# Decoder layer on one core: where the first stage normalises, masks and forms its gate complement

## The edit

- The two normalisations (`on`, `x1`; four instructions in a step) leave VectorE. VectorE forms nb = -mean * rstd in one small instruction in the same place; ScalarE applies rstd * a + nb as an Identity activation, `x1` between the logarithm and the exponential of the gates, `on` after that exponential.
- 1 - f (`kk`, 448 columns) leaves GpSimd, and is an Identity activation of ScalarE, behind `on` and ahead of the copy of x1T. Like before it waits until the hats of the group before are done.
- A masked copy runs only over the columns that its level reaches: 192, 320, 192, 224 and 448 in place of 448 five times.
- TensorE transposes x1 behind all five levels, not ahead of the last.

```diff
+REACHED = [(64, 1, 112, 48), (32, 1, 112, 80), (16, 3, 32, 16), (8, 7, 16, 8), (0, 1, 112, 112)]
+
+def reached(a, level):
+
+    first, n, stride, length = REACHED[level]
+    a = a.rearrange("p (g t) -> p g t", g=SEG)[:, :, first:first + length]
+    return a if n == 1 else bass.AP(tensor=a.tensor, offset=a.offset, ap=[list(a.ap[0]), list(a.ap[1]), [stride, n], list(a.ap[2])])
...
                     for l in range(LEVELS):
-                        if l == LEVELS - 1 and there(g - 2, N):
-                            transpose_x1()
                         turn = g * LEVELS + l
...
-                elif there(g - 2, N):
+                if there(g - 2, N):
                     transpose_x1()
...
-                def normalise():
-
-                    if there(g - 1, N):
-                        dve.wait_ge(s["rstd_done"], g)
-                        after(dve, s["onT_ps"], g - 1)
-                        for b in range(2):
-                            ts = dve.tensor_scalar(on[:, b, :], og[:, b, :], mv[:, 0, b, 0:1], rstd[:, 0, b:b + 1], ALU.subtract, ALU.mult)
-                        ts.then_inc(s["on_done"], 1)
-                    if there(g - 2, N):
-                        dve.wait_ge(s["rstd_done"], g)
-                        after(dve, s["x1T_ps"], g - 3)
-                        after(dve, s["x1_kept"], g - 3)
-                        for b in range(2):
-                            ts = dve.tensor_scalar(x1[k][:, b, :], r1[:, b, :], mv[:, 1, b, 0:1], rstd[:, 1, b:b + 1], ALU.subtract, ALU.mult)
-                        ts.then_inc(s["x1_done"], 1)
+                def shifts():
+
+                    if there(g - 1, N) or there(g - 2, N):
+                        of = slice(kinds(g)[0], kinds(g)[-1] + 1)
                         dve.wait_ge(s["rstd_done"], g)
+                        dve.scalar_tensor_tensor(nb[:, of, :], mv[:, of, :, 0], -1.0, rstd[:, of, :], ALU.mult, ALU.mult).then_inc(s["nb_done"], 1)
...
-                        dve.copy_predicated(aT[k][:, :], masks[:, l, :], a_bank[(k * LEVELS + l) % 2][0:S, 0:W]).then_inc(s["a_masked"], 1)
+                        dve.copy_predicated(reached(aT[k][:, :], l), reached(masks[:, l, :], l), reached(a_bank[(k * LEVELS + l) % 2][0:S, 0:W], l)).then_inc(s["a_masked"], 1)
...
                     act.activation(lp[:, :, :], ex[:, :, :], ACT.Ln, bias=m.one[:, :]).then_inc(s["l_done"], 1)
+                if there(g - 2, N):
+                    act.wait_ge(s["nb_done"], g)
+                    after(act, s["x1T_ps"], g - 3)
+                    after(act, s["x1_kept"], g - 3)
+                    for b in range(2):
+                        cp = act.activation(x1[k][:, b, :], r1[:, b, :], ACT.Identity, bias=nb[:, 1, b:b + 1], scale=rstd[:, 1, b:b + 1])
+                    cp.then_inc(s["x1_done"], 1)
+                if there(f, N):
                     act.wait_ge(s["l_done"], f + 1)
                     after(act, s["k_done"], f)
                     after(act, s["q_done"], f)
                     act.activation(sg[:, :, :], lp[:, :, :], ACT.Exp, scale=-1.0).then_inc(s["f_done"], 1)
+                if there(g - 1, N):
+                    act.wait_ge(s["nb_done"], g)
+                    after(act, s["onT_ps"], g - 1)
+                    for b in range(2):
+                        cp = act.activation(on[:, b, :], og[:, b, :], ACT.Identity, bias=nb[:, 0, b:b + 1], scale=rstd[:, 0, b:b + 1])
+                    cp.then_inc(s["on_done"], 1)
+                if there(f, N):
+                    act.wait_ge(s["f_done"], f + 1)
+                    after(act, s["hats_done"], f)
+                    act.activation(kk[:, :, :].rearrange("p g s -> p (g s)"), sg[:, 0, :], ACT.Identity, bias=m.one[:, :], scale=-1.0).then_inc(s["k_done"], 1)
                 if there(g - 2, N):
                     act.wait_ge(s["x1T_ps"], g - 1)
...
-                if there(f, N):
-
-                    after(pool, s["hats_done"], f)
-                    pool.wait_ge(s["f_done"], f + 1)
-                    apart(pool, m)
-                    pool.tensor_scalar(kk[:, :, :].rearrange("p g s -> p (g s)"), sg[:, 0, :], -1.0, 1.0, ALU.mult, ALU.add).then_inc(s["k_done"], 1)
```

More of the change, by code:

```diff
@@ L179, in gla_phase @@
     rstd = sb("rstd", [S, 2, 2])
+    nb = sb("nb", [S, 2, 2])
     names = ("keep_here w_here w_in_high w_in_low w_g1_high w_g1_low x_high x_low zeroed hats_zeroed lnw_folded q_ps lg_ps v_ps g1_ps gate_ps a_ps o_ps onT_ps att_ps x1T_ps "
              "pre_lg pre_q e_done l_done f_done k_done q_done cum_done dist_done dec_done hats_done a_masked "
-             "gpre_done gex_done glog_done gate_done v_sb g1_sb og_done st_done mv_done lnv_done rstd_done on_done "
+             "gpre_done gex_done glog_done gate_done v_sb g1_sb og_done st_done mv_done lnv_done rstd_done nb_done on_done "
              "onT_sb r1_done x1_done x1T_sb x1_kept").split()
@@ L366, in step @@
                     dve.wait_ge(s["gate_done"], g)
+                    after(dve, s["on_done"], g - 1)
                     dve.tensor_tensor(og[:, :, :].rearrange("p b e -> p (b e)"), o_bank[0:S, :], gate[nk][:, :], ALU.mult).then_inc(s["og_done"], 1)
@@ L371, in step @@
                     dve.wait_ge(xr_in[k], half * 16)
+                    after(dve, s["x1_done"], g - 2)
                     dve.tensor_tensor(r1[:, :, :].rearrange("p b e -> p (b e)"), gate_bank[0:S, :], xr[k][:, :, :].rearrange("p b e -> p (b e)"), ALU.add).then_inc(s["r1_done"], 1)
@@ L401, in step @@
                         if l == 2:
-                            normalise()
+                            shifts()
                         dve.wait_ge(s["a_ps"], g * LEVELS + l + 1)
@@ L454, in step @@
                     act.wait_ge(s["lnv_done"], g)
-                    after(act, s["on_done"], g - 1)
-                    after(act, s["x1_done"], g - 2)
+                    after(act, s["nb_done"], g - 1)
                     act.activation(rstd[:, of, :], lnv[:, of, :], ACT.Exp, scale=-0.5).then_inc(s["rstd_done"], 1)
```

## The program it belongs to

```python
# x: (32, 112, 256); three blocks, each followed by a layer norm. First stage = gated linear attention:
u = x @ W_in.T
v, q, lg = jnp.split(u, 3, axis=-1)
q = silu(q); f = sigmoid(lg); k = 1.0 - f; g = log_sigmoid(lg)
# per head (2 heads of 128): S = exp(g_t) * S + k_t v_t^T ; o_t = q_t S
gate = sigmoid(x @ W_g1.T @ W_g2.T)
o = o * gate
o = (o - mean(o)) * rsqrt(var(o) + 1e-5) * ln_w
x = layernorm(x + o @ W_out.T)
x = layernorm(x + cross_attention(x, ctx))   # 16 heads, 375 context rows
x = layernorm(x + ffn(x))                    # hidden 1024, GELU
```

## Baseline

| | |
|---|---|
| median of 3 runs | 1156.37 us (1151.95 to 1158.4) |
| the profiled execution | 1155.42 us, span 1153.5 us |
| granted TensorE clock, mean | 0.942 |
| busy over the span: PE / PEld / DVE / ACT / POOL | 83% / 66% / 70% / 50% / 50% |
| the first stage | until about 329 us of the span |
| one steady step of it | 17.3 us |
| its last four steps, which start no new group | about 288 to 329 us |

### One profiled run, no edit

How to read it: one execution, slowest core, us unless ns; L and a number is a source line. 1 busy time by engine, 2 the same in 40 slices (tenths; PEclk the granted TensorE clock), 3 DMA queues, 4 the chain that set the end, 5 groups by cost and what they waited for, 6 DMA issues and landing times. The chain is left out here.

```text
span 1153.5 us, 27759 instructions
## 1 busy us (share of the span) xinstructions
PE 957.8 (83%) x9176; PEld 757.9 (66%) x9176; DVE 805.3 (70%) x1459; ACT 576.6 (50%) x1172; POOL 579.1 (50%) x679
## 2 busy tenths in 40 slices
PE   3677787788724799999999999999984799999996
PEld 2677777777612466666666666676663588888776
DVE  3689999999642466666666666666753967777775
ACT  1455555555311266667766766667772213332222
POOL 4666667666355555555555555555201533333333
PEclk9799999999955699999999999999996799999999
DMA  4100110100015877777777766777601100000001
GB/s 124 33 25 17 32 32 16 32 24 8 16 43 127 215 172 171 180 182 177 165 183 175 168 175 171 167 176 182 152 4 52 43 5 21 21 20 19 18 19 32
DMA packets 88739, 103.68 MB, mean 90 GB/s; under 512 B 33586, under 2 KB 81780, under 8 KB 85492
## 3 DMA queue, kind: packets, MB, share of 16 engines
q1 hardware_dynamic: 88676, 102.87, 36.1%
HBM read 74.81 MB, written 27.87 MB: 89 GB/s over the span
## 5 line engine op out<-in xcount | busy, mean ns | idle before, releaser
L895 DVE TENSOR_REDUCE nm<-bank 112x1 bf16<-112x375 f32 (+1 forms) x352 | 243.5, 723 | 112.2 <-PE bank L804 112.0
L931 ACT ACTIVATE PT<-bank 128x448 f32<-128x448 f32 x384 | 205.3, 545 | 146.9 <-PE bank L817 144.3
L804 PE MATMUL bank<-KS,QS 126*112 126x375 bf16 x512 | 141.8, 338 | 10.8 <-ACT mT L956 5.2
L817 PEld LDWEIGHTS bank<-QS,KS 127*128 127x128 bf16 x1536 | 109.7, 98 | 59.1 <-ACT PT L931 10.9
L817 PE MATMUL bank<-QS,KS 127*128 127x112 bf16 x1536 | 139.3, 213 | 8.4 <-DMA QS<-mT 5.4
L1313 POOL TENSOR_TENSOR hT<-h,hT 128x448 fp32r<-128x448 f32 x64 | 81.7, 1310 | 128.5 <-DVE hT L123 128.5
L1278 ACT ACTIVATE h<-bank,b 128x448 f32<-128x448 f32 x64 | 40.7, 636 | 123.7 <-PE bank L1153 119.6
L130 PEld LDWEIGHTS bank<-w,hT 128*112 128x112 f32 x768 | 94.5, 177 | 8.5 <-issue 6.0
L130 PE MATMUL bank<-w,hT 128*112 128x256 f32 x768 | 98.9, 285 | 1.4 <-POOL hT L1313 1.4
L782 PE MATMUL bank<-PT,V 128*17 128x112 f32 x3072 | 98.5, 261 | 0.2 <-ACT aT L936 0.2
L1019 POOL TENSOR_TENSOR xres<-x,b_rows 112x256 f32 (+1 forms) x32 | 23.2, 726 | 148.2 <-DVE x L912 148.2
(11 more groups left out here) (161 smaller groups left out, 2032.8 us busy)
## 6 DMA issues: line engine op xcount, KB each, us to landing
k_parts<-kp SPq DMA_DIRECT2D x32, 562.5 KB, 5.0
KS<-k_parts SPq DMA_DIRECT2D x32, 562.5 KB, 5.3
KS<-k_parts SPq DMA_DIRECT2D x32, 375.0 KB, 5.9
ctxK<-in_ctxT SPq DMA_DIRECT2D x32, 187.5 KB, 2.8
KS<-k_parts SPq DMA_DIRECT2D x32, 187.5 KB, 6.0
ctxV<-in_ctxT SPq DMA_DIRECT2D x32, 187.5 KB, 3.9
q_parts<-qp SPq DMA_DIRECT2D x16, 336.0 KB, 4.4
QS<-q_parts SPq DMA_DIRECT2D x32, 168.0 KB, 5.6
```

Source lines behind the costliest of these rows:

```text
L804: mm = pe.matmul(mx_bank[bank_of(g, h - first)][0:S, 0:SC], QS[kk][jj][0:SHIFT_ROW, h, :], KS[kk][jj][0:SHIFT_ROW, h, :], start=True, stop ...
L817: mm = pe.matmul(st_bank[slot % 2][:, i * S:(i + 1) * S], KS[k][j][:, u * 4 + i, CHUNK[c]:CHUNK[c] + 128], QS[k][j][:, u * 4 + i, :], star ...
L895: dve.tensor_reduce(nm[:, first:first + n], src, AX.X, ALU.max, negate=True).then_inc(s["max_done"], 1)
L931: act.activation(PT[(j * SLOTS + slot) % RING][:, :], st_bank[slot % 2][:, 0:W], ACT.Exp).then_inc(s["pt_done"], 1)
```

## A guess before measuring

VectorE, busy 16.40 of 17.30 us, looked like the limit, with a second loop through GpSimd's hats nearly as long. A 17.1 us step gives 3 us over 14 steps, the last steps 1 to 2: 1152 us, range 1142 to 1161.

## On the chip

Run time went up by 5.1%.

The changed kernel takes 1215.75 us (median; 1207.96 to 1216.82) against 1157.38 us for the kernel before in the same comparison: ratio 1.0506, 95% interval 1.0471 to 1.0541. It is slower by 5%.

The account below looks back on a forecast made before the run.

Parts of the forecast that it names:

- no change somewhat likelier than a gain: Whole kernel: within 0.5% had chance 0.44, faster by over 0.5% had 0.36, slower had 0.20.
- this chain: First-stage step, from the hats' end to the clipping of the gate logits: 3.9 us, against 3.82 before, so no earlier.
- their 2.42 us of before: First-stage step, TensorE's value and gate matmuls: taken at 2.42 us, the stretch from 160.81 to 163.23 before the change.
- The slower side: First stage: ScalarE's longer queue delays output-gate exponentials and decays; step 17.7 us, time 1162 us; slower had chance 0.20.
- The rest of the loop is unchanged: First-stage loop outside the chain: unchanged, save perhaps 0.2 to 0.3 us from GpSimd's splitting of x moving.
- VectorE's relief: First-stage step: VectorE's busy time falls from 16.40 to about 13.0 us, 3.4 us taken from it.
- ScalarE's new load: First-stage step: five more ScalarE instructions, some 2.1 us at 545 ns for 448 columns, on 10.00 us; it has room.
- The last steps: Last steps of the first stage, without the second loop: shorter masked copies give 1 to 2 us.
- most of VectorE's relief turns into waiting: First-stage step: most of the 3.4 us taken from VectorE becomes waiting on VectorE, including at the gate-logit clipping.
- the case that the x1T copy is not held up: First stage: the step could fall towards 16.3 us and the time to 1141 us; no chance of its own given.

## Looking back

### Why the prediction was wrong

The prediction said 1152 us, within 1142 to 1161, no change somewhat likelier than a gain. The changed kernel took 1215.75 us. Two causes of about the same size make up the loss: of the 60.9 us between the two profiled executions 26.4 arise in the first stage and 31.7 in the second. The prediction had named the place of the first cause but not its size, and the second cause not at all.

**Main cause in the first stage: ScalarE's 1 - f waits at the head of the queue, TensorE idles behind it, and its clock halves.** 1 - f may not be written until GpSimd has done the hats of the group before, and the x1T copy, which TensorE's value matmuls need, stands behind it. The prediction saw this chain: hats, 1 - f, x1T copy, value and gate matmuls, the clipping of the gate logits on VectorE. It put the chain at 3.9 us by taking the matmuls at their 2.42 us of before. That term failed. TensorE had nothing to do for 2.7 to 3.8 us ahead of them, and in the stretch that followed the trace shows a granted clock of 0.50 to 0.65, where 0.50 is the lower level, 1.2 GHz: the matmuls took 3.7 to 4.6 us, and in the step with 4.61 the chain took 5.89. The page "TensorE: Matmul & The Clock Gate" of the Trainium skill says in its part on the HAM clock gate that the throttled state is the default and activity releases it. The trace agrees in so far as the clock was down behind the idle stretches of 2.7 to 3.8 us. With TensorE given useless matmuls during the wait, and ScalarE's queue left as it was, the value and gate matmuls took 2.53 us at a clock of 1.00 and the chain 3.90 us, the prediction's figure; the step fell from 19.6 to 18.1 us. In one step of that kernel, with TensorE idle for 1.7 us as in the others, the clock was down all the same (0.59), and there the chain took 5.41 us and the step 19.5. With the wait taken away by a second buffer for 1 - f the step was 17.15 us. With 1 - f moved behind ScalarE's copy of v it was 16.42 us, against 17.3 before the change, and the first stage ended 39.5 us earlier than in the changed kernel.

**The slower side was named, too small.** The prediction's strongest way to a slower kernel was that ScalarE's longer queue, with 1 - f waiting in it, delays the later exponentials, at 17.7 us a step. The step was 19.6. The 17.7 had no sum behind it and no term for the clock; and behind the clipping of the gate logits nothing was later: from there to the next hats it took 5.8 us in the changed kernel and 6.1 before.

**"The rest of the loop is unchanged" missed as well.** The prediction left out that with VectorE done earlier its scan runs while GpSimd forms the hats, and not behind them, beside 1 - f. The GpSimd instruction over the scan took 2.2 to 2.3 us in place of 1.2, and the hats 8.33 and 7.98 us in two steps of the changed kernel, and 8.24 with 1 - f behind v, in place of 7.39. That is 0.6 to 0.9 us in a step. With 1 - f moved to ScalarE and nothing else changed, VectorE was slow, the scan ran behind the hats, that GpSimd instruction took 1.18 us, and the hats took 7.39. The page "SBUF — State Buffer" of the Trainium skill says (Terms) that VectorE and GpSimd share a port pair, held by one of them for a whole instruction; the 1.1 us that GpSimd loses to a scan of 1.07 us agree with it in size. But GpSimd's instruction had started 0.3 us ahead of the scan there, and in the next step both grew: the scan took 1.54 us, and the hats' last instruction 1.92 in place of 1.15.

**Main cause in the second stage: the place of ScalarE's attention loop in its program.** The prediction took the stages that the diff does not touch as unchanged. The change adds 60 instructions to ScalarE's first-stage program (387 to 447 ahead of the attention loop). In every kernel with 446 or 447 the second stage took 589 to 593 us, with stalls on ScalarE that nothing releases (up to 4.6 us in the changed kernel, six of them, 20.5 us in all; up to 5.4 us in the kernel with two buffers) and 47 packets of instruction fetch; with 387, 402 and 507 it took 559 to 562 us, with 27 or 28 packets. None of the kernels with 387, 402 or 507 shows such a stall. The kernel before with 60 idle semaphore increments took 1185.65 us in place of 1156.09, and the changed kernel with 60 more took 1182.54 in place of 1215.75. So it is the place, not what the added instructions do. That the stalls are fetches of code is inferred from the packets; no trace ties a packet to a stall. The loop has five passes: 31.7 us are 6.3 us a pass, and the added 0.17 MB are 34 KB a pass. The page "Runtime: NRT & Kernel Launch" of the Trainium skill says, under Instruction fetch mechanics, that an engine like ScalarE holds two blocks of 16 KiB, 256 instructions each, and that a taken branch to a block outside of them stalls until it is fetched. The added 34 KB a pass agree with two such blocks. By these figures a loop of 268 instructions spans a third block only when it begins in the last 11 places of one, an estimate by that page. Where exactly the block boundaries lie in this program is not seen in any run.

**What was right.** VectorE's relief: from 16.40 to 12.3 us a step in the mean of nine (12.8 in one of them), predicted 13.0. ScalarE's new load: from 10.0 to 12.1 us, predicted 2.1 more; this is in part luck, as each new instruction was dearer than reckoned (585 ns over 256 columns and 668 ns over 448, reckoned at 545 ns for 448), and instructions that stand back to back overlap by about 0.1 us in the trace. The last steps gained about what was forecast: from the last hats to the second stage 28.9 us in place of 31.0, predicted 1 to 2 us. That most of VectorE's relief turns into waiting: with 1 - f behind the v copy VectorE is relieved of 3.8 us a step, and the step gains 0.9 (17.3 to 16.42). And what the prediction gave for the case that the x1T copy is not held up, towards 16.3 us a step and 1141 us: this order measured 16.42 us, and 1145.84 with the second cause gone too.

**The third stage.** The remaining 2.8 us arise there, and do not follow the change. In the traces of the two kernels and the seven variants it took 263.3 to 263.6 us six times (the kernel before and the changed kernel with 60 idle instructions among them) and 265.7 to 266.3 us three times (the changed kernel, the one with two buffers for 1 - f, the one with 1 - f behind the v copy and 60 idle instructions). From 30 to 60 us behind its start the granted clock is 0.89 in these three and 0.94 in the six. What decides between the two stays open.

**With both causes gone nothing of the loss is left.** With 1 - f behind the v copy and 60 idle instructions, the kernel took 1145.84 us, against 1156.09 before, ratio 0.9915 (0.9887 to 0.9943), 0.9% faster. The idea of the change is sound by 10 us; its order on ScalarE and the length of its code turned it into a loss of 58.

### What to carry to other kernels

When a wait moves to the head of an in-order queue, list all that stands behind it; and when a chain comes out with TensorE idle for some microseconds (2.7 to 3.8 here), price its matmuls at the lower clock as well, from rows at that clock. An instruction whose result is needed late should stand late in the queue, behind those that feed TensorE. If a stage that the diff does not touch gets slower, compare the fetch queue's packets and the "issue" waits with the kernel before, and try a few idle instructions ahead of the loop on the engine that stalls: that is a cheap test, and it may be the remedy.

### What the runs showed of the hardware

- Sixty instructions that do nothing cost 29.6 us in one kernel and gave back 33.2 us in another, by the place of a loop of 268 instructions, on the same engine, that they shift.
- Ahead of the same value and gate matmuls, TensorE idled 0.99 us with 1 - f moved alone, 1.53 us with two buffers for 1 - f and 1.62 us with the added matmuls, and they took 2.50 to 2.54 us; behind an idle stretch of 3.82 us, in the changed kernel, they ran at a granted clock of 0.50 and took 4.61 us. But with the added matmuls the clock was 0.59 in one step behind 1.71 us idle, as long as in the steps beside it.
- A GpSimd multiplication over 448 columns took 2.18 to 2.28 us with a VectorE scan of 1.07 us inside it, against 1.23 us in the mean of the kernel before, and 1.18 us where only 1 - f had been moved and the scan ran behind the hats.
- An Identity activation of ScalarE over 256 columns took 585 ns, and over 448 columns 668 ns.
